# Attention rows transposed one slot later, loads in pieces, a weight split on GpSimd

## The edit

The transpose of the attention rows and the split of what it gives move from slot u+7 to slot u+8 on all three engines; in VectorE's order the split moves from behind the sums and the shift of the scores to between the products and the sums. The load of steps 8 to 23 becomes four loads of four steps, issued in slots 4 to 7; the loads of the gate bias and of the LSTM's recurrent weight are issued in slots 6 and 8. The low part of the LSTM's input weight is computed on GpSimd instead of VectorE, in slot 4 on both.

```diff
-TURN = 7
+TURN = 8
...
-        X_LOADS = [(0, 2), (2, 8), (8, 24)] + [(a, a + CHUNK) for a in range(XRING, T, CHUNK)]
+        X_LOADS = [(0, 2), (2, 8)] + [(a, a + CHUNK) for a in range(8, XRING, CHUNK)] + [(a, a + CHUNK) for a in range(XRING, T, CHUNK)]
...
             sp.dma_start(stage_x[:], lstm_x_in.rearrange("p k h g -> p k (h g)")).then_inc(ld_wx, 16)
-            load_x(2)
-            sp.dma_start(gate_bias[:], gate_bias_in).then_inc(ld_gate_bias, 16)
...
+                if 4 <= slot < 8:
+                    load_x(slot - 2)
                 if slot == 4:
+                    sp.wait_ge(ad_done, 2)
+                    spread_relay()
+                if slot == 6:
+                    sp.dma_start(gate_bias[:], gate_bias_in).then_inc(ld_gate_bias, 16)
+                if slot == 8:
                     sp.wait_ge(av_mm, 1)
                     sp.dma_start(lstm_wh[:], lstm_h_in).then_inc(ld_lstm, 16)
-                    sp.wait_ge(ad_done, 2)
-                    spread_relay()
...
-                    load_x(3 + c)
+                    load_x(6 + c)
...
+            def split_wx(k):                      # on GpSimd
+                pool.wait_ge(wx_hi_done, k + 1)
+                hi = wx_hi[:, k].rearrange("p h g -> p (h g)")
+                nc.gpsimd.tensor_tensor(wx_lo[:, k].rearrange("p h g -> p (h g)"), stage_x[:, k], hi.bitcast(f32),
+                                        ALU.subtract).then_inc(wx_lo_done, 1)
...
+                if slot == 4:
+                    for k in range(KT):
+                        split_wx(k)
...
                 if slot == 4:                     # on VectorE
...
-                    for k in range(KT):
-                        split_w(wx_lo[:, k].rearrange("p h g -> p (h g)"), stage_x[:, k],
-                                wx_hi[:, k].rearrange("p h g -> p (h g)"), wx_hi_done, wx_lo_done, k)
...
                 u = step_of(slot, SCORES)
                 if u is not None:
                     products(u)
+                w = step_of(slot, TURN)
+                if w is not None:
+                    split_att(w)
+                if u is not None:
                     sum_products(u)
                     if u % 2 == 1:
                         shift_scores(u // 2)
-                u = step_of(slot, TURN)
-                if u is not None:
-                    split_att(u)
```

## The computation

```python
def reference(x, cond, ...):
    x = x + rnn(x, cond, L0_Wx, L0_Wh, L0_b)      # h = tanh(h @ Wh + x_t @ Wx + b), step after step
    x = x + attention(x, cond, ...)               # 16 heads of 64
    x = x + lstm(x, cond, L2_Wx, L2_Wh, L2_b)     # gates = x_t @ Wx + h @ Wh + b
    x = x + rnn(x, cond, L3_Wx, L3_Wh, L3_b)
    return x

def attention(x, ax, ...):
    q, k = x @ WQ + bq, x @ WK + bk
    # each position looks at four places: the relay (from ax), and its left neighbour, itself, its right one
    K = concat([ax @ WK + bk, k[t-1], k[t], k[t+1]]);  V = concat([ax @ WV + bv, k[t-1], k[t], k[t+1]])
    a = softmax(sum(q * K) / 8)
    return (sum(a * V)) @ WO + bo
```

## Baseline

| | |
|---|---|
| median of 3 runs | 735.49 us (734.96 to 736.63) |
| the profiled execution's own time | 736.36 us |
| its span | 734.6 us |
| granted TensorE clock, mean | 0.984 of full speed |
| PE busy | 685.6 us (93%) |
| DVE busy | 589.1 us (80%) |
| ACT busy | 439.8 us (60%) |
| POOL busy | 419.1 us (57%) |
| chain that ended last | PE 43%, DVE 31%, issue 9%, ACT 8%, DMA 7% |

### One profiled run, no edit

One profiled execution on the slowest core, in us unless ns is written; L12 is line 12 of the kernel. 1 busy time (PEld: TensorE's weight loads), 2 busy tenths in 40 slices (PEclk: granted clock), 3 DMA queues, 4 the chain that ended last, 5 costly groups with the idle time before them and its releaser, 6 DMA issues.

```text
span 734.6 us, 12944 instructions
## 1 busy us (share of the span) xinstructions
PE 685.6 (93%) x4237; PEld 476.9 (65%) x4237; DVE 589.1 (80%) x966; ACT 439.8 (60%) x1026; POOL 419.1 (57%) x452
## 2 busy tenths in 40 slices
PE   7777889999999999999999999999999999897986
PEld 4565757676676767676676767666676767574653
DVE  2579998888889798888889798888889798898331
ACT  3633465766566575756666565766667575664583
POOL 1138866656666577556656576556656676566210
PEclk9989999999999999999999999999999999998998
DMA  8922111111111021211111021111112111100000
GB/s 306 328 60 73 30 29 30 29 30 33 42 44 44 16 58 30 57 23 37 44 39 49 16 58 31 49 32 36 44 26 55 23 44 30 47 13 14 16 1 29
DMA packets 22114, 36.62 MB, mean 50 GB/s; under 512 B 3616, under 2 KB 11424, under 8 KB 21408
## 3 DMA queue, kind: packets, MB, share of 16 engines
q1 hardware_dynamic: 22048, 35.80, 18.2%
HBM read 13.76 MB, written 4.19 MB: 24 GB/s over the span
## 4 chain that ended last, share of the span: by engine, by line
PE 43%; DVE 31%; issue 9%; ACT 8%; DMA 7%; POOL 1%; SPq 0%; DVEq 0%; ACTq 0%; POOLq 0%
DVE weighing L756 9%; PE ps_lstm L898 8%; DMA key<-key 6%; DVE score L763 5%; PE ps_rnn L869 4%; PE ps_k L919 4%; PE ps_o L919 4%; PE ps_o L920 4%; PE ps_o L921 4%; PE ps_rnn L876 3%; PE ps_k L921 3%; PE ps_k L920 3%; DVE weighing L735 3%; DVE att_lo L779 3%; ACT key L494 3%
## 5 line engine op out<-in xcount | busy, mean ns | idle before, releaser
L341 POOL TENSOR_TENSOR att<-relay_weight,relay_d 128x512 f32<-128x512 f32 x64 | 68.2, 1066 | 115.6 <-DVE relay_weight L723 109.9
L898 PE MATMUL ps_lstm<-lstm_wh,h 128*64 128x512 f32 x512 | 120.9, 593 | 0.7 <-ACT h L484 0.4
L756 DVE TENSOR_TENSOR weighing<-ps_q,key 128x1536 f32<-128x1536 f32 (+1 forms) x84 | 113.4, 1370 | 7.5 <-DMA key<-key 3.9
L346 POOL TENSOR_TENSOR weighing<-weighing 128x512 f32<-128x512 f32 x64 | 85.9, 1342 | 55.5 <-DVE weighing L735 55.3
L735 DVE TENSOR_TENSOR weighing<-ps_w,key 128x1536 f32<-128x1536 f32 (+1 forms) x84 | 113.4, 1370 | 1.1
L763 DVE TENSOR_REDUCE score<-weighing 128x24 f32<-128x1536 f32 x64 | 112.2, 1753 | 2.2
L391 ACT ACTIVATE rows<-ps_rnn 128x256 f32<-128x256 f32 (+1 forms) x80 | 27.3, 341 | 105.9 <-PE ps_rnn L876 105.8
L351 POOL TENSOR_TENSOR att<-weighing 128x512 f32<-128x512 f32 x64 | 82.1, 1282 | 9.5 <-POOL weighing L348 0.4
L348 POOL TENSOR_TENSOR weighing<-weighing,att 128x512 f32<-128x512 f32 x64 | 82.4, 1287 | 0.0
L684 DVE SCALAR_TENSOR_TENSOR gates<-gates,cell 128x128 f32<-128x128 f32 x64 | 23.1, 361 | 64.8 <-ACT gates L475 64.8
L869 PE MATMUL ps_rnn<-rnn_w,X 128*64 128x256 f32 (+1 forms) x640 | 74.0, 353 | 0.5 <-ACT ps_rnn L403 0.4
(11 more groups left out here) (108 smaller groups left out, 1680.8 us busy)
## 6 DMA issues: line engine op xcount, KB each, us to landing
key<-key SPq DMA_DIRECT2D x128, 128.0 KB, 2.2
out<-X SPq DMA_DIRECT2D x16, 256.0 KB, 2.5
X<-x_in SPq DMA_DIRECT2D x10, 256.0 KB, 3.1
rnn_w<-rnn_in SPq DMA_DIRECT2D x2, 512.0 KB, 3.8
key<-wk_in SPq DMA_DIRECT2D x1, 1024.0 KB, 7.5
weighing<-wq_in SPq DMA_DIRECT2D x1, 1024.0 KB, 10.0
lstm_wh<-wv_in SPq DMA_DIRECT2D x1, 1024.0 KB, 11.8
stage_x<-lstm_x_in SPq DMA_DIRECT2D x1, 1024.0 KB, 15.1
```

The costliest lines, as they stand in the source:

```text
L346: nc.gpsimd.tensor_tensor(mix[:, 0], mix[:, 0], mix[:, 1], ALU.add).then_inc(mix_pair, 1)
L756: last = nc.vector.tensor_tensor(prod[:, j:j + n], ps_q[:].unsqueeze(1).broadcast_to([P, n, HALF]), key[:, h, a:a + n], ALU.mult)
L898: last = nc.tensor.matmul(ps_lstm[half * N:(half + 1) * N], h2[:, k], lstm_wh[:, k, half], start=False, stop=(k == KT - 1), skip_group_che ...
```

## On the chip

Change in run time: +15.8%.

The changed kernel takes 850.19 us (median of 3 runs, 847.17 to 852.9) against 735.49 us: ratio 1.1583, 95% interval 1.1549 to 1.1617. It is slower by 115 us.

The account below looks back on a forecast made before the run. TensorE and VectorE were taken to set the pace in turns, TensorE in the two projection slots of every four. 735.5 us plus 85 of waits less 4 at the start gave about 816; predicted 815 us, range 797 to 830.

Parts of the forecast that it names:

- TensorE will wait for the low part: Output projection slots: TensorE waits for VectorE's products and low part, 2.9 us even, 2.8 us odd, 85 us over 15 chunks.
- The delay passes on through the recurrences and the gates: Behind the projection: recurrences, then gates VectorE already waits for, carry the 5.7 us per chunk into the next slot, not caught up.
- The low part ahead of the sums: VectorE's order in the slot: placing the low part before the sums saves 1.75 us against after them; the wait remains.
- A gain of 2 to 5 us at the start: Kernel start: two 1.23 us weight splits leave VectorE and up-front loads no longer precede the key moves; 2 to 5 us, once.
- The sum, 735.5 + 85 - 4, about 816 us: Whole kernel: time before, plus 85 us of projection waits, less 4 us gained at the start, about 816 us.

## Afterwards

### Why the direction was right and the size wrong

**Main cause.** The change makes the low part of the attention rows in the same slot as the output projection that needs it. TensorE waits for it 2.63 us in the even and 2.35 us in the odd projection slot (82.3 us in all), and after most of these waits runs part of the projection at the lower clock. With the transpose alone put back one slot the kernel took 732.51 us instead of 850.19: this move is the loss of 118 us, and the loads, GpSimd's split and VectorE's new order are none of it. Of the 118 us, 87.5 are the wait, which stays when the idle TensorE is given matmuls whose results nobody reads (819.98 us), and about 30 are the clock, which those matmuls give back.

Point by point:

- *TensorE will wait for the low part, 2.9 us in the even slot and 2.8 us in the odd one, 85 us in all.* The mechanism held, and so did the total: 82.3 us of waits, 87.5 us of time. With TensorE kept busy, so that the clock stays full, the even slot is 3.0 and the odd one 2.6 us longer than before. That the waits add up so closely is in part luck: in the steady part they are 2.63 and 2.35 us, which over 15 chunks would be 75 us, and longer ones in the first chunk (6.0 and 3.6 us) and in the last but one (4.5 us) make up for it.
- *The delay passes on through the recurrences and the gates, and isn't caught up.* This held: VectorE's wait for the gates behind the even projection went from 2.21 to 6.90 us, the lower clock included, and the two slots without a projection keep their 8.7 and 9.0 us.
- *The low part ahead of the sums saves 1.75 us against behind them, without removing the wait.* The direction held, and the size was too small, since it counted the wait alone: with the low part behind the sums the waits grew by 64 us, about 2 us each, and the kernel by 86 us to 936.59 us. The granted clock fell from 0.948 to 0.901 with it, which can account for the rest.
- *A gain of 2 to 5 us at the start.* The first products start 5.3 us earlier and with the transpose put back the lead is 8.2 us at slot 6, but only 5.1 us of it reach the end of that trace; timed, that kernel is at 0.9985 of the time before, interval 0.9963 to 1.0006, so the gain isn't told from nothing.
- *The sum, 735.5 + 85 - 4, about 816 us.* This is the step that failed. It took each wait at its own length and everything behind it at the durations of the kernel before, whose granted clock is 1.00 in these slots. Here most of the waits that left TensorE idle also slowed what followed: in the changed kernel the first 3 us of a projection, 413 to 416 us, are granted 0.50. The sum had no term for this, and it measured 30 us. With TensorE kept busy in the waits the kernel takes 819.98 us, inside the range of 797 to 830 and 4 us from the sum.

That the idle time brings the fall of the clock is shown by the traces: in the changed kernel the granted clock was full ahead of the waits, TensorE then idled 2.3 to 2.6 us, and 0.50 was granted for about 3 us; with extra matmuls in place of most of the idle time it was 1.00 from 150 to 600 us. The Trainium skill, page "TensorE: Matmul & The Clock Gate", section "Part 1: The HAM clock gate", says that a gate lets the array run at 1.2 or at 2.4 GHz, by how busy it has lately been. The trace agrees, with 0.50 and 1.00 as the two levels. The same page, section "HAM oscillation — how this bites in real kernels", tells of short bursts of matmuls that start at the lower clock after each wait, again and again. In the even slots here it is the same pattern, with a wait for VectorE in the place of one for DMA; in an odd one the clock falls, where it does, in the middle of the projection.

What stays open: in the even projection slots of the steady part, 18 to 58, the clock falls in 10 of 11, in the odd ones, 19 to 59, in only 4 of 11 (slot lengths of 15.6 us where it falls and 14.1 us where it doesn't), after the same wait: 2.29 us came ahead of a fall in slot 19 and of none in slot 23. No run shows what decides it.

### What to carry to other kernels

When a stage of a software pipeline is moved one slot on, look at what consumes it: if producer and consumer now meet in one slot, a consumer that gets there first waits for everything that the producing engine does ahead of it in that slot. Price an idle TensorE on the critical path twice, once for the wait and once for matmuls behind it that may run at half clock; here, with waits of 2.3 to 2.6 us, the second was a third of the first. If the wait can't be avoided, order the matmuls so that those whose operands are ready come first: 16 of 24 ahead of the wait brought 850.19 us down to 760.19.

### What was not expected of the hardware

- Waits of 2.3 to 2.6 us, on a TensorE that had been busy for 9.75 of the 10.4 us ahead of one of them, were mostly followed by a granted clock of 0.50 for about 3 us. It can fall some time after the wait: in the odd slot the projection ran for 1.1 us at full clock and was then granted 0.51.
- Matmuls whose results nobody reads made the kernel faster: 540 of them, 2.4 us ahead of each low part, took 850.19 us to 819.98.
